# The first layer's rows turned by DMA transposes with a ring of four, and the weight loads issued from ScalarE's queue

### What does this kernel compute?

```python
h = relu(layernorm(x)); x = x + relu(h @ w_self.T + (adj @ h[:, 0])[:, None] * w_neigh.sum(1))   # layer 0
h = relu(layernorm(x)); x = x + relu(cat(h @ W_self + b_self, mean_nb(h) @ W_nb + b_nb) @ W_comb + b_comb)
h = relu(layernorm(x)); x = x + lrelu(h @ W_line.T + b_line) + lrelu(mean_first_64_nb(h) @ W_nb.T + b_nb)
h = relu(layernorm(x)); x = x + elu(attention over adj, 8 heads of 64)                          # layer 3
```

### What does the change do?

The first layer's tiles are turned by DMA transposes as well, issued by SyncE two tiles ahead of TensorE, between loads of `x`; `hT` has four slots in layer 0 instead of two. TensorE's transposes and ScalarE's copies from PSUM in layer 0 are gone. The slots of `halves`, still two, come free when the DMA transpose has landed. The ten loads of later weights and biases leave SyncE's queue; ScalarE issues them in three groups, after its steps 2, 6 and 10 of layer 0. SyncE's loop of layer 0 is written out, without a hardware loop.

```diff
--- before.py
+++ after.py
@@ -140,7 +140,7 @@
         Wt = carve(Z, 0, [2, 2, KT, D], f16)
         xn = carve(Z, 16384, [2, D], f32)
         halves = carve(Z, 20480, [2, 2, D], f16)
-        hT = carve(Z, 24576, [2, 2 * KT, P], f16)
+        hT = carve(Z, 24576, [4, 2 * KT, P], f16)
         stage = carve(Z, 28672, [2, D], f32)
         blk = carve(Z, 32768, [2, NT, P], bf16)
         x_stage = carve(Z, 32768, [4, D], f32)
@@ -255,6 +255,8 @@
 
         def turned(l, t, s):
 
+            if l == 0:
+                return S(f"h0T{s % 4}"), 4 * (t - s % 4) + 16
             return S(f"hT{s % 2}"), 8 * (t - s % 2) + 16 + 8 * NT * (l - 1)
 
         def adj_count(t, s4):
@@ -329,10 +331,7 @@
                 s = s4 % 2
                 dve.wait_ge(S("p_hi"), b0 + t + 1)
                 if inner(t, 2):
-                    if l == 0:
-                        dve.wait_ge(S("p_tr"), t - 1)
-                    else:
-                        dve.wait_ge(*turned(l, t - 2, s))
+                    dve.wait_ge(*turned(l, t - 2, s4 - 2))
                 dve.scalar_tensor_tensor(halves[:, s, 1, :], xn[:, s, :], 0.0, halves[:, s, 0, :], ALU.max, ALU.subtract)\
                     .then_inc(S("p_lo"), 1)
 
@@ -384,27 +383,20 @@
         def project_act(act, l):
             b0 = NT * l
 
-            def deviation(t, s):
+            def deviation(t, s4):
+                s = s4 % 2
                 act.wait_ge(S("p_var"), b0 + t + 1)
                 act.activation(sd[:, s, :], veps[:, s, :], ACT.Sqrt, scale=1.0 / H_SCALE ** 2).then_inc(S("p_sd"), 1)
 
-            def high_part(t, s):
+            def high_part(t, s4):
+                s = s4 % 2
                 act.wait_ge(S("p_xn"), b0 + t + 1)
                 if inner(t, 2):
-                    if l == 0:
-                        act.wait_ge(S("p_tr"), t - 1)
-                    else:
-                        act.wait_ge(*turned(l, t - 2, s))
+                    act.wait_ge(*turned(l, t - 2, s4 - 2))
                 act.activation(halves[:, s, 0, :], xn[:, s, :], ACT.Relu).then_inc(S("p_hi"), 1)
 
-            def transposed(t, s):
-                act.wait_ge(S("p_tr"), t + 1)
-                if inner(t, 2):
-                    act.wait_ge(S("p_mm"), t - 1)
-                act.activation(hT[:, s].rearrange("p a b -> p (a b)"), PS[:, s, :].bitcast(f16), ACT.Copy)\
-                    .then_inc(S("p_hT"), 1)
-
-            def results(t, s):
+            def results(t, s4):
+                s = s4 % 2
                 act.wait_ge(S("p_mm"), b0 + t + 1)
                 if l == 0:
                     act.activation(own0[:, t, :], PS[:, 2 + s, :], ACT.Copy, scale=UNSCALE).then_inc(S("p_free"), 1)
@@ -421,34 +413,41 @@
 
                 pipeline(act, [(-1, deviation), (-1, high_part), (-3, terms)])
                 return
-            pipeline(act, [(-1, results)] + ([(1, transposed)] if l == 0 else []) + [(4, deviation), (3, high_part)])
-
-        def turn_pe(pe):
-
-            def turn(t, s):
-                pe.wait_ge(S("p_lo"), t + 1)
-                if inner(t, 2):
-                    pe.wait_ge(S("p_hT"), t - 1)
-                for part in range(2):
-                    for k in range(KT):
-                        c = part * KT + k
-                        ins = pe.transpose(PS[:, s, :].bitcast(f16)[:, c * P:(c + 1) * P],
-                                           halves[:, s, part, k * P:(k + 1) * P], ident_h[:, :])
-                ins.then_inc(S("p_tr"), 1)
-            return turn
+            stages = [(-1, results), (4, deviation), (3, high_part)]
+            if l:
+                pipeline(act, stages)
+                return
+
+            pipeline(act, stages, period=4, until=3)
+            act.dma_start(raw[1], w_self1.rearrange(by_rows, p=P)).then_inc(S("raw1"), 16)
+            act.dma_start(wc[:, 0], w_comb[0:D, :].rearrange(by_rows, p=P)).then_inc(S("wc0"), 16)
+            pipeline(act, stages, period=4, begin=3, until=7)
+            with nc.allow_non_contiguous_dma(reason="biases as columns"):
+                act.dma_start(bcol[:, 0, :], b_self1.rearrange("(t p) -> p t", p=P)).then_inc(S("bcol"), 16)
+                act.dma_start(bcol[:, 1, :], b_nb1.rearrange("(t p) -> p t", p=P)).then_inc(S("bcol"), 16)
+            act.dma_start(raw[2], w_nb1.rearrange(by_rows, p=P)).then_inc(S("raw2"), 16)
+            act.dma_start(wc[:, 1], w_comb[D:2 * D, :].rearrange(by_rows, p=P)).then_inc(S("wc1"), 16)
+            pipeline(act, stages, period=4, begin=7, until=11)
+            act.dma_start(biasB[:, :], b_comb.partition_broadcast(P)).then_inc(S("biasB"), 16)
+            act.dma_start(raw[3], w_line2.rearrange(by_rows, p=P)).then_inc(S("raw3"), 16)
+            act.dma_start(a12[:, 0, :], a1.rearrange("h o -> (h o)").partition_broadcast(P)).then_inc(S("a12"), 16)
+            act.dma_start(a12[:, 1, :], a2.rearrange("h o -> (h o)").partition_broadcast(P)).then_inc(S("a12"), 16)
+            pipeline(act, stages, period=4, begin=11, until=NT + 1)
 
         def turn_sp(sp, l, t):
 
-            s = t % 2
+            s = t % (2 if l else 4)
             sp.wait_ge(S("p_lo"), NT * l + t + 1)
-            if t >= 2:
+            if l == 0 and t >= 4:
+                sp.wait_ge(S("p_mm"), t - 3)
+            if l and t >= 2:
                 if l < 3:
                     sp.wait_ge(S("p_mm"), NT * l + t - 1)
                 else:
                     sp.wait_ge(S("f_mm"), t - 1)
                     sp.wait_ge(S(f"h_out{s}"), parity_count(t, s) - 16)
-            sp.dma_start_transpose(out=hT[:, s], in_=halves[:, s].rearrange("p a b -> p (a b)"))\
-              .then_inc(S(f"hT{s}"), 16)
+            sp.dma_start_transpose(out=hT[:, s], in_=halves[:, t % 2].rearrange("p a b -> p (a b)"))\
+              .then_inc(turned(l, t, t)[0], 16)
 
         def project_pe(pe, l):
             b0 = NT * l
@@ -457,11 +456,9 @@
             else:
                 pe.wait_ge(S("wt"), 16 * sum(len(MATS[k]) for k in range(1, l + 1)))
 
-            def products(t, s):
-                if l == 0:
-                    pe.wait_ge(S("p_hT"), t + 1)
-                else:
-                    pe.wait_ge(*turned(l, t, s))
+            def products(t, s4):
+                s, slot = s4 % 2, s4 % (2 if l else 4)
+                pe.wait_ge(*turned(l, t, s4))
                 if inner(t, 2):
                     pe.wait_ge(S("p_free"), b0 + t - 1)
                 outs = [(PS[:, 2 + s, :], lambda part, k: Wt[:, 0, part, k, :])]
@@ -471,11 +468,11 @@
                     for k in range(KT):
                         for dst, w in outs:
                             for wpart in wparts:
-                                ins = pe.matmul(dst, hT[:, s, hpart * KT + k, :], w(wpart, k),
+                                ins = pe.matmul(dst, hT[:, slot, hpart * KT + k, :], w(wpart, k),
                                                 start=hpart == 0 and k == 0 and wpart == 0,
                                                 stop=hpart == 1 and k == KT - 1)
                 ins.then_inc(S("p_mm"), 1)
-            pipeline(pe, ([(1, turn_pe(pe))] if l == 0 else []) + [(0, products)])
+            pipeline(pe, [(0, products)], period=2 if l else 4)
 
 
         def aggregate_dve(dve, l, part="rest"):
@@ -604,20 +601,11 @@
                     sp.dma_start(x_stage[0:TAIL, s4, :], x_in[t * P:N, :]).then_inc(S(f"x{s4}"), 16)
                 else:
                     sp.dma_start(x_stage[:, s4, :], x_in[bass.ts(t, P), :]).then_inc(S(f"x{s4}"), 16)
-            pipeline(sp, [(0, load_x)], period=4)
-
-
-            sp.dma_start(raw[1], w_self1.rearrange(by_rows, p=P)).then_inc(S("raw1"), 16)
-            sp.dma_start(wc[:, 0], w_comb[0:D, :].rearrange(by_rows, p=P)).then_inc(S("wc0"), 16)
-            with nc.allow_non_contiguous_dma(reason="biases as columns"):
-                sp.dma_start(bcol[:, 0, :], b_self1.rearrange("(t p) -> p t", p=P)).then_inc(S("bcol"), 16)
-                sp.dma_start(bcol[:, 1, :], b_nb1.rearrange("(t p) -> p t", p=P)).then_inc(S("bcol"), 16)
-            sp.dma_start(raw[2], w_nb1.rearrange(by_rows, p=P)).then_inc(S("raw2"), 16)
-            sp.dma_start(wc[:, 1], w_comb[D:2 * D, :].rearrange(by_rows, p=P)).then_inc(S("wc1"), 16)
-            sp.dma_start(biasB[:, :], b_comb.partition_broadcast(P)).then_inc(S("biasB"), 16)
-            sp.dma_start(raw[3], w_line2.rearrange(by_rows, p=P)).then_inc(S("raw3"), 16)
-            sp.dma_start(a12[:, 0, :], a1.rearrange("h o -> (h o)").partition_broadcast(P)).then_inc(S("a12"), 16)
-            sp.dma_start(a12[:, 1, :], a2.rearrange("h o -> (h o)").partition_broadcast(P)).then_inc(S("a12"), 16)
+            def turn_h0(t, s4):
+                turn_sp(sp, 0, t)
+            pipeline(sp, [(7, load_x), (2, turn_h0)], period=4, until=NT)
+
+
             sp.wait_ge(S("p_mm"), NT)
             for k in range(KT):
                 sp.dma_start(w3_in[:, k, :].rearrange("p (h o) -> p h o", o=O),
```

### Where does the old version spend its time?

One profiled execution on the slowest core, in us unless ns is written; L12 is line 12 of the kernel. 1 busy time (PEld: TensorE's weight loads), 2 busy tenths in 40 slices (PEclk: granted clock), 3 DMA queues, 4 the chain that ended last, 5 costly groups with the idle time before them and its releaser, 6 DMA issues.

```text
span 1529.5 us, 31902 instructions
## 1 busy us (share of the span) xinstructions
PE 1408.1 (92%) x13478; PEld 943.0 (62%) x13478; DVE 1120.3 (73%) x1853; ACT 751.5 (49%) x666; POOL 13.5 (1%) x24
## 2 busy tenths in 40 slices
PE   3997767799999999999999999799999999999996
PEld 2544656544444444444444444348999999999996
DVE  3728766699633333598577777579999999999996
ACT  3744767722200000122101111297999999999970
POOL 0010000000000000000000000001000000000000
PEclk8999888889999999999999999999999999999998
DMA  2386999456430000122222233465031230330210
GB/s 89 88 261 222 308 301 272 115 131 152 117 110 27 27 27 28 42 48 48 55 69 83 82 89 102 138 198 154 2 96 36 62 96 20 78 96 9 51 39 19
DMA packets 207180, 152.66 MB, mean 100 GB/s; under 512 B 174684, under 2 KB 174882, under 8 KB 201932
## 3 DMA queue, kind: packets, MB, share of 16 engines
q1 hardware_dynamic: 206784, 148.99, 35.2%
q10 hardware_dynamic: 288, 2.10, 0.3%
HBM read 91.77 MB, written 34.05 MB: 82 GB/s over the span
## 4 chain that ended last, share of the span: by engine, by line
PE 82%; DVE 8%; DMA 6%; issue 2%; ACT 2%; POOL 0%; SPq 0%; DVEq 0%; ACTq 0%; POOLq 0%
PE PS L542 27%; PE PS L1376 27%; PE PS L474 19%; DMA arena<-arena 4%; PE PS L571 3%; DVE rows L1130 2%; PE PS L1324 1%; PE PS L1293 1%; DVE arena L1213 1%; PE PS L1339 1%; PE PS L1343 1%; PE PS L435 1%; DVE small L1208 1%; DVE small L1009 1%; ACT neigh_code L903 1%
## 5 line engine op out<-in xcount | busy, mean ns | idle before, releaser
L1376 PE MATMUL PS<-arena,rows 128*128 128x130 f16 x7744 | 461.3, 224 | 14.9 <-DVE rows L1130 14.9
L1376 PEld LDWEIGHTS PS<-arena,rows 128*128 128x128 fp8e5 x7744 | 460.0, 99 | 16.4 <-DVE rows L1130 16.2
L934 ACT ACTIVATE rows<-arena,small 128x2816 int8<-128x2816 f32 x176 | 448.1, 2628 | 13.3 <-DMA arena<-f_rows 7.0
L542 PE MATMUL PS<-rows,arena 128*128 128x512 f16 x1936 | 422.8, 380 | 5.4 <-DVE rows L362 3.4
L542 PEld LDWEIGHTS PS<-rows,arena 128*128 128x128 bf16 x1936 | 188.2, 98 | 231.5 <-DVE rows L362 3.9
L474 PE MATMUL PS<-arena 128*128 128x512 f16 x1320 | 293.5, 383 | 9.9 <-DMA arena<-arena 9.9
L474 PEld LDWEIGHTS PS<-arena 128*128 128x128 f16 x1320 | 129.5, 99 | 164.0 <-issue 16.1
L389 ACT ACTIVATE small<-small 128x1 f32<-128x1 f32 x88 | 17.6, 199 | 366.0 <-DVE small L311 366.0
L487 DVE TENSOR_SCALAR arena<-neigh_code 128x2816 bf16 (+1 forms) x44 | 71.2, 1618 | 129.6 <-PE PS L542 129.6
L1130 DVE SCALAR_TENSOR_TENSOR rows<-rows,small,neigh_code 128x704 int32<-128x704 int32 x176 | 158.7, 940 | 4.2 <-PE PS L1376 4.0
L1133 DVE SCALAR_TENSOR_TENSOR rows<-rows,neigh_code 128x704 int32<-128x704 int32 x176 | 144.5, 880 | 1.5 <-PE PS L1376 1.5
(11 more groups left out here) (163 smaller groups left out, 1075.0 us busy)
## 6 DMA issues: line engine op xcount, KB each, us to landing
rows<-in_adj SPq DMA_DIRECT2D x21, 1354.0 KB, 7.4
arena<-f_rows SPq DMA_DIRECT2D x8, 1408.0 KB, 9.8
self_rows<-arena SPq DMA_DIRECT2D x22, 256.0 KB, 3.1
arena<-self_rows SPq DMA_DIRECT2D x22, 256.0 KB, 2.6
x_rows<-rows SPq DMA_DIRECT2D x22, 256.0 KB, 2.0
h_rows<-arena SPq DMA_DIRECT2D x22, 256.0 KB, 2.0
arena<-h_rows SPq DMA_DIRECT2D x22, 256.0 KB, 2.8
arena<-x_rows SPq DMA_DIRECT2D x8, 704.0 KB, 8.0
```

The source lines that it names most:

```text
L542: ins = pe.matmul(PS[:, 6 + s, :], blk[:, s, j, :], Y[:, j, part, :], start=j == 0 and part == 0, stop=j == NT - 1 and part == 1)
L934: act.activation(signs[:, s % SRING, :], frow[h % 2][:, :], ACT.Sign, bias=nf2[:, h, j:j + 1], scale=-1.0).then_inc(S("l_sign"), 1)
L1376: ins = pe.matmul(PS[:, b, :].rearrange("p (s c) -> p s c", s=2)[:, :, c:c + OC], near8[:, unit(h, part, j) % RING, i * P:(i + 1) * P], pi ...
```

### How fast was the old version?

| what | value |
|---|---|
| time, median of 3 runs | 1522.14 us (1519.8 to 1528.36) |
| the profiled execution's own time | 1531.3 us |
| its span | 1529.5 us |
| TensorE busy | 1408.1 us (92%) |
| VectorE busy | 1120.3 us (73%) |
| ScalarE busy | 751.5 us (49%) |
| first of layer 0's transposes on TensorE starts | 26.8 us |
| ScalarE's last copy of layer 0's results ends | 98.8 us |
| ReLU to the high part (L398), mean | 0.63 us |
| low part (L336), mean | 0.69 us |
| copy of a turned tile from PSUM (L404), mean | 1.02 us |
| weight loads from SyncE's queue (L610 to L620), issued | 74.3 to 84.5 us |

### What happened to the run time?

Slower: a run takes 0.94% more time than it did.

| what | before | after |
|---|---|---|
| time, median of 4 runs each | 1525.25 us | 1542.29 us (1539.78 to 1545.2) |
| ratio to the kernel before | | 1.0094, 95% interval 1.0068 to 1.0121 |
| span of the profiled execution | 1529.5 us | 1543.3 us |
| layer 0's last copy of results starts | 98.21 us | 113.12 us |
| layer 1's first product starts | 309.46 us | 323.40 us |

The kernel became slower, and in the profiled executions all of it happened in layer 0: its end came 14.9 us later, layer 1 began 13.9 us later, and the span grew by 13.8 us. Later stages took what they took before. The ratio amounts to 14.3 us and agrees with the traces; the two medians of four runs lie 17.0 us apart.

What follows compares the result with a forecast made beforehand. The prediction took TensorE to set layer 0's pace: 9.9 us of transposes saved, less 3 us lost beside the weight loads, gives 7 us gained and 1515 us, range 1508 to 1527.

Steps and rivals of the forecast that it cites:

- TensorE sets the pace of layer 0: In layer 0 a tile takes 0.45 us of transposes and 2.59 us of products; removing 22 x 0.45 saves 9.9 us.
- The two slots for the tiles waiting to be turned: Layer 0's `halves` ring needs 2.35 us a tile, under 2.59 of products, while landings take less than about 3.5 us.
- While a group loads, landings take 5 to 6 us: In layer 0, while a group of weights loads, transposes land in 5 to 6 us and a tile takes 3.3 to 3.7.
- other side: In layer 0 landings stay near 9.88 us, ten tiles exceed 5 us each, time 1537 us; slower by over 0.5%: 0.15.
- Three groups of about four tiles lose some 10 us at most: Layer 0's tiles slowed beside the three groups of weight loads lose some 10 us at most, before any hiding.
- The four slots for turned tiles hide more than half of that: Layer 0's ring of four, about two tiles ahead, hides more than half of some 10 us; 3 us of loss kept.
- What layer 0 gains or loses moves the rest: Behind layer 0 the chain goes on through TensorE's and VectorE's weight work, so layer 0's saving moves the whole rest forward.

### Why was the prediction wrong?

**The main cause.** The weight loads were moved into a stretch whose DMA engines the new transposes had nearly filled (a DMA share of 0.87 to 0.90 without the loads). DMA transposes issued beside a group of loads landed after 7.0 to 11.0 us instead of 3.1 us, two behind each of the three groups. Three times TensorE ran out of turned tiles; it idled 14.5 us in all, and then ran its next products at 1.2 GHz, which cost 8.7 us more. Against these 23 us stand 9.0 us of saved transposes. Each half alone shows that it takes both: with the DMA transposes and the loads left behind them, the kernel took 1521.48 us (ratio 0.9966, no gap, no landing over 4.8 us); with TensorE's transposes and the early loads, 1527.57 us (ratio 1.0003). Only both together are slower, 1.0094.

Point by point:

- *TensorE sets the pace of layer 0, and its transposes are on the path: 9.9 us to gain.* Right, a little too large. Two of the 22 transposes ran before the first product, so 9.0 us are saved; with the loads behind, layer 0 ended 8.75 us earlier.
- *The two slots for the tiles waiting to be turned, each free again when its transpose has landed, allow 2.35 us a tile, under TensorE's 2.59, while landings stay under about 3.5 us.* Right without loads: all 264 products ran without a gap.
- *While a group loads, landings take 5 to 6 us.* This is the step that failed. They took 7.0 to 11.0 us, and the three that emptied TensorE 11.0, 9.7 and 9.2 us. The prediction had seen that the DMA would be nearly full and then priced it as a mild delay. The kernel before had rows for a higher price: transposes beside the adjacency loads took 9.88 us, which the prediction kept for its other side, and of the five 1024 KB weight loads issued close together three landed after 9.6 us or more. One of them:

```profile
rows<-in_L_gnn_W_nb SPq DMA_DIRECT2D x1, 1024.0 KB, 9.6
```

The room can be estimated from shares. With `x` and the transposes alone, 30 to 82 us held 0.90 x 20 + 0.87 x 20 + 0.57 x 12 = 42 us of full DMA. In the kernel with early loads and no DMA transposes, ScalarE's queue with the loads held 0.471 x 38 = 18 us. That is 60 us of DMA in a layer that runs 59.5 us at TensorE's pace: nothing is left. Run together they took more, 0.79 x 84 = 66 us from 30 to 114 us. In the changed kernel ScalarE's queue held 60.1% of the engines' time from 38 to 50 us and SyncE's 38.2%, with two transposes under way for about 10 us each that by the shares below need an estimated 1.4 us of all engines. With the loads left behind, SyncE's queue held 89.5% from 30 to 50 us.

- *Three groups of about four tiles lose some 10 us at most.* The sum was low: twelve tiles at 3.3 to 3.7 us instead of 2.59 are 8.5 to 13.3 us.
- *The four slots for turned tiles hide more than half of that; 3 us remain.* This failed too, and not only with the step before. The lead is three tiles: a transpose is issued once the products four tiles back are done, plus 3.0 us of hand-overs (35.30 to 38.28 us), and TensorE has 3 x 2.59 = 7.8 us of work meanwhile. So 7.8 - 3.0 = 4.8 us of landing are free at the first group, and 11.0 - 4.8 = 6.2 us is the first gap (6.38 measured). By this sum a single landing of 5 to 6 us is almost hidden, but landings in series weren't. With the same loads spread one by one, ten landings took 4.7 to 7.3 us, near the prediction's own figure; TensorE's gaps were still 10.5 us together, and layer 0 ended at 104.59 us, 15.1 us later than with the loads behind. That kernel was slower than the one before (1.0034). Four slots for the tiles waiting to be turned didn't mend it: 1.0025 with spread loads, where one landing beside a 1024 KB load took 10.75 us, and 1.0053 with three groups.
- *No term for the clock.* A gap was taken to cost its own length. Behind the second gap a tile's twelve products took 5.31 us, at a granted clock of 0.50, instead of 2.59 us.
- *What layer 0 gains or loses moves the rest.* Right: 14.9 us at the end of layer 0, 13.9 us at layer 1's first product.
- *The way to the other side: landings near the 9.88 us of the adjacency stage make ten tiles go at over 5 us each, 25 us lost, 1537 us.* Its landings came true. Its sum came out near by luck: six transposes landed late, not ten, and 8.7 of the 23 us lost were the clock's, which it didn't have.

The Trainium skill says in "DMA: Bandwidth & Descriptors", section "Issuing engines are not separate DMA queues", that DMAs started by different engines run on the same 16 DMA engines and interleave. The traces agree: the loads were on ScalarE's queue and the transposes on SyncE's, and the landing still went from 3.1 to 11.0 us.

Not settled: how the DMA engines divide their time between a transpose and a load in flight. That the first late transpose of each group landed 0.2 to 0.9 us behind the group's last load is measured, and the reason isn't; nor is it explained that a landing is 5.5 us in one case and 10.75 us in another, both beside one 1024 KB load. Not tested: loads cut into smaller pieces, loads placed between the transposes on SyncE's own queue, and a longer lead. In the chain the lead is set by ScalarE's fixed order, in which the copy of the results of four tiles back stands ahead of a tile's ReLU, and no run changed that order.

### What carries over to other kernels?

When work moves from an engine to the DMA, add up the DMA's own time in that stretch, share times length, for everything that will run there, before moving anything else into it; the sum is an estimate, and here the traffic took more when it ran together (66 us against 60). A transfer that something waits for shouldn't share a nearly full stretch with bulk loads that nobody needs yet; here it paid to put them behind it, on the same queue. And the price of a gap on TensorE can be more than the gap: here 14.5 us of gaps cost another 8.7 us of slow products.

### What did the runs show of the hardware?

- A DMA transpose of 256 KB took more of the DMA engines than a load of 256 KB. At 3.04 us a tile the loads of `x` held the share at 0.29, 0.88 us of all engines a tile; with transposes, at 2.59 us a tile, it was 0.87 to 0.90, some 2.3 us a tile, which leaves an estimated 1.4 us for the transpose. From 70 to 82 us of the kernel with the loads behind, 1.31 MB moved, five transposes of 256 KB and no `x`, at a share of 0.57: 0.57 x 12 / 5 = 1.4 us each. The Trainium skill's "Advanced Engine Details and Errata", section "X-Bar Transpose (TRN2)", calls transposes as fast as regular DMAs; by the shares of this case they weren't.
- More transposes in flight didn't bring the next one sooner: with four slots for the parts one landing took 10.75 us, where the same loads with two slots gave 7.3 us at most.
- The issue of a transpose held SyncE's queue for 1.23 us in most cases, and for up to 5.34 us while a group of loads was in flight on ScalarE's queue.
- Behind idle times of 4.46 and 3.65 us on TensorE the granted clock was 0.50, the 1.2 GHz level, for the next 5 us; in the kernel with spread loads the tile behind a gap of 2.91 us took 4.31 us instead of 2.59, while behind a gap of 1.57 us the granted clock stayed at 1.00.
